# Another order of work in the taps' stage: distances, relus and copies on ScalarE, hats and gathers on TensorE

## The edit

On ScalarE, the relu of chunk 3 goes ahead of the copy of tap 3, and the distances of chunk 4 go ahead of the copy of the products of image 0. On TensorE, `hats(5)` and the x half of `hats(6)` go ahead of the first two gathers and the y half behind them; `gather(4)` goes ahead of `x_hats(8)`; `y_hats(8)` goes directly behind `x_hats(8)`, ahead of `gather(5)` and `gather(6)`. No instruction that computes is added or taken away. `wait_ge(lo_ready, 7)` is new as a written line, `wait_ge(hi_ready, K2)` is gone.

```diff
@@ TensorE
             hats(4)
+            hats(5)
+            pe.wait_ge(lo_ready, 7)
+            x_hats(6)
             pe.wait_ge(z_ready, 2)
             gather(0)
             gather(1)
-            hats(5)
-            hats(6)
+            y_hats(6)
             gather(2)
             gather(3)
             hats(7)
+            gather(4)
             pe.wait_ge(lo_ready, K2)
-            pe.wait_ge(hi_ready, K2)
             x_hats(8)
-            gather(4)
+            y_hats(8)
             gather(5)
             gather(6)
-            y_hats(8)
             gather_direct(7)
@@ ScalarE
             distances(3)
+            whole_hats(3)
             keep_x(3)
-            whole_hats(3)
             keep_x(4)
+            distances(4)
             keep_products(0)
-            distances(4)
             keep_x(5)
             whole_hats(4)
```

## What the kernel has to compute

```
py = dy + ky + hh                     # sampling position of each of the 9 taps
px = dx + kx + ww
sampled = bilinear_gather(x, py, px)  # zero outside the image
y = einsum('ncphw,ocp->nohw', sampled, deform_w)
y = batch_norm(y);  x1 = y * sigmoid(y)
```

## Where the time went without the edit

| what | value |
|---|---|
| time, median of 3 (range) | 78.85 us (78.84 to 79.1) |
| profiled execution: its own time | 78.94 us |
| span of its slowest core (all cores) | 77.1 us (76.1 to 77.1) |
| busy share of the span: PE, PEld, DVE, ACT, POOL | 88%, 57%, 73%, 64%, 32% |
| granted TensorE clock, mean of each core | 0.995 to 1.0 of full speed |
| L1092 DVE, product of the hats | 9 times, 1220 ns each |
| L870 ACT, copy of the x hat | 9 times, 594 ns each |
| L333 POOL, low half of a hat | 7 times, 672 ns each; 7.3 us idle before them |

### Profiler output for the unedited kernel

The page is one execution under the profiler, slowest core; times in us unless marked ns, Lnnn a source line. Parts: engine busy times, 40 slices in busy tenths (PEclk is TensorE's granted clock), DMA queues, the critical chain, the costliest instruction groups (busy, mean ns, idle before and its releaser), DMA issues.

```text
span 77.1 us, 1304 instructions; the slowest of 8 cores (76.1 to 77.1 us)
## 1 busy us (share of the span) xinstructions
PE 67.9 (88%) x432; PEld 43.7 (57%) x432; DVE 56.0 (73%) x106; ACT 49.1 (64%) x102; POOL 24.8 (32%) x49
## 2 busy tenths in 40 slices
PE   5999989659599999999799987989999998997950
PEld 2333756436264558774676845758887674854510
DVE  4353888993955149598999999999997468369620
ACT  1577599795361172999899996869943269129500
POOL 7930007572899640343000004334123005002200
PEclk9999999999999999999999999999999999999999
DMA  1899998950000000014434000000000000000001
GB/s 18 222 168 295 287 266 154 185 71 10 0 0 0 4 0 0 0 39 100 112 68 102 0 0 0 0 4 0 8 0 0 0 0 0 0 0 0 0 0 34
DMA packets 2902, 4.14 MB, mean 54 GB/s; under 512 B 880, under 2 KB 2448, under 8 KB 2768
## 3 DMA queue, kind: packets, MB, share of 16 engines
q1 hardware_dynamic: 2704, 4.00, 23.1%
q10 hardware_dynamic: 192, 0.06, 0.3%
HBM read 3.21 MB, written 0.07 MB: 43 GB/s over the span
## 4 chain that ended last, share of the span: by engine, by line
PE 57%; DVE 14%; issue 13%; ACT 10%; POOL 2%; POOLq 1%; DVEq 0%; ACTq 0%
PE PSUM L634 7%; PE PSUM L433 5%; PE PSUM L514 5%; DVE HST L1143 4%; PE PSUM L483 4%; PE PSUM L836 3%; PE PSUM L444 3%; PE PSUM L790 3%; PE PSUM L474 3%; PE PSUM L612 3%; PE PSUM L502 3%; PE PSUM L818 2%; PE PSUM L594 2%; DVE MN L1186 2%; PE PSUM L828 2%
## 5 line engine op out<-in xcount | busy, mean ns | idle before, releaser
L1092 DVE TENSOR_TENSOR MB<-PSUM,WX 128x1024 f32<-128x1024 f32 x9 | 10.6, 1220 | 3.3 <-ACT WX L870 2.5
L1143 DVE TENSOR_TENSOR_SCAN HST<-DA,DBX 128x512 f32<-128x512 f32 x10 | 12.4, 1237 | 0.5 <-ACT DA L946 0.3
L634 PE MATMUL PSUM<-HC,WIDE 128*128 128x256 f32 x40 | 10.2, 382 | 0.0
L612 PE MATMUL PSUM<-BC,SELBC 128*128 128x256 bf16 x40 | 6.8, 273 | 1.4 <-DVE DBX L1129 0.5
L634 PEld LDWEIGHTS PSUM<-HC,WIDE 128*128 128x128 f32 x40 | 6.9, 190 | 1.0 <-DVE HC L1159 0.2
L870 ACT ACTIVATE WX<-PSUM 128x512 f32<-128x512 f32 x9 | 5.2, 594 | 3.1 <-PE PSUM L474 3.0
L333 POOL TENSOR_TENSOR HS<-AB,HS 64x256 f16<-64x256 f32 x7 | 4.6, 672 | 7.3 <-DVE HS L1083 7.1
L1129 DVE TENSOR_TENSOR DBX<-PSUM,U 128x512 f32<-128x512 f32 x10 | 6.7, 666 | 0.0
L433 PE MATMUL PSUM<-WARM 128*128 128x512 bf16 x14 | 5.7, 524 | 0.9 <-POOL WARM L309 0.9
L1154 DVE TENSOR_TENSOR HC<-HST,PSUM 128x512 f32<-128x512 f32 x9 | 6.1, 674 | 0.0
L612 PEld LDWEIGHTS PSUM<-BC,SELBC 128*128 128x128 f16 x40 | 3.4, 97 | 4.5 <-DVE HC L1154 1.2
(11 more groups left out here) (197 smaller groups left out, 149.4 us busy)
## 6 DMA issues: line engine op xcount, KB each, us to landing
WIDE<-in_wide SPq DMA_DIRECT2D x1, 1216.0 KB, 10.5
SMALLW<-in_small SPq DMA_DIRECT2D x1, 416.0 KB, 12.2
DTG<-DT SPq DMA_DIRECT2D x6, 64.0 KB, 2.0
U<-UP SPq DMA_DIRECT2D x6, 64.0 KB, 2.1
SELBC<-in_selbc SPq DMA_DIRECT2D x1, 256.0 KB, 12.2
FIRST<-in_first SPq DMA_DIRECT2D x1, 252.0 KB, 3.0
SELXY<-in_selxy SPq DMA_DIRECT2D x1, 192.0 KB, 3.9
SELPH<-in_selph SPq DMA_DIRECT2D x1, 192.0 KB, 4.2
```

The source lines that it names most:

```text
L612: mm = pe.matmul(bank(to)[:, j * L:(j + 1) * L], SELBC[:, SJ * t + SU * u + j, :], scan_order(BC[:, g, :], g), start=True, stop=True)
L634: mm = pe.matmul(to, WIDE[:, W_SUMC if g < NG else W_SUMH, :], scan_order(HC[:, n % 2, j, :], g), start=(n == 0 and j == 0), stop=last)
L1092: dve.tensor_tensor(MB[:, t % M_RING, :, :], bank(HAT_BANKS[t % 2] + 1, 2).rearrange("p (c n) -> p c n", c=NC2), WX[:, t % 2, :].unsqueeze ...
L1143: dve.tensor_tensor_scan(HST[:, i, :, :].rearrange("p s n -> p (s n)"), DA[:, n % DA_RING, :, :].rearrange("p s n -> p (s n)"), DBX[:, i, ...
```

## Forecast, written ahead of the run

The prediction took the taps' stage to be bound by a loop through ScalarE, GpSimd, TensorE and VectorE. Hat 7 1.19 us earlier, less 0.1 us for turns, gave some 1.1 us: 78.85 - 1.1 = 77.75 us, likely 77.4 to 78.35.

## Measured

New time over old: 0.9871, so faster.

| what | before | after |
|---|---|---|
| time, median of 4 runs each (range) | 78.84 us (78.79 to 79.1) | 77.89 us (77.75 to 77.97) |
| ratio, 95% interval | | 0.9871 (0.9844 to 0.9897) |
| profiled execution: own time, span of its slowest core | 78.94, 77.1 us | 77.75, 76.0 us |
| busy TensorE, VectorE, ScalarE | 67.9, 56.0, 49.1 us | 67.8, 56.1, 49.0 us |
| granted TensorE clock of a core | 0.995 to 1.0 | 0.998 to 1.0 |

By the medians the kernel is 0.95 us faster. By the ratio, which is not formed from the medians, it is 1.02 us, and the interval of the ratio makes it 0.81 to 1.23 us. No engine works less: what went is waiting. The kernel after has one written line more in TensorE's part, so every line behind it has a number one larger (L870 is now L871); the hats and gathers (L474, L483, L514, L502) stand above it and keep theirs.

What follows compares the result with a forecast made beforehand.

Steps and rivals of the forecast that it cites:

- A relu 1 us earlier gives low halves 1 us earlier: ScalarE and GpSimd, chunk 3: relu from 15.02 to about 14.05 us, cast at 14.96, low halves of taps 5 and 6 at 16.3 and 16.95.
- VectorE's product as a part of the loop that binds the stage: Taps' stage: the loop includes VectorE's product; tap 5's product starts at about 17.65 us, without its 1.24 us wait before 18.82.
- Hats 5 no longer stand behind two gathers that wait for a copy: TensorE: hats 5 go ahead of two gathers waiting for image 0's products' copy, so tap 5's copy comes at about 17.0 us.
- Chunk 4 follows: relu at 17.5, hat 7 at 19.86, 1.19 us earlier: ScalarE's chunk 4 relu moves from 18.69 to 17.5 us, tap 7's low half ends at 19.75, TensorE's hat 7 starts at 19.86.
- 0.1 us lost to added turns between hats and gathers: TensorE: added turns between hats and gathers were estimated to cost 0.1 us.
- What is won there reaches the end: First layer's output is on the path to the end, so some 1.1 us should go from the total.
- The way to a slower time, x_hats(6) waiting ahead of gathers that could run: TensorE: late tap-3 copy delays products, x_hats(6) waits for GpSimd, about a microsecond of gathers precedes hat 7: 79.4 us; slower: 0.04.

## Afterwards

### Why the prediction was right

The main cause of the 0.95 us: TensorE waits 1.13 us less (0.45 instead of 1.58 us) between hat 3 and hat 7, the spreading of the x hats of taps 3 and 7, since the relu of chunk 3 runs ahead of the copy of tap 3 on ScalarE and, together with that, hats 5 run ahead of gathers 0 and 1 on TensorE. With these two moves alone the kernel took 77.86 us, ratio 0.988 (0.9831 to 0.993), as with the whole change (77.89 us, 0.9871). The relu's move alone gave a ratio of 0.9975 (0.9952 to 0.9999), the hats' move alone 0.999 (0.9961 to 1.0019). In the stretch from hat 3 to hat 7 the two bring 0.22 and 0.14 us one by one, and 1.12 us together.

The waits show why the two need each other. Hats 5 ahead of gathers 0 and 1 put 1.0 us of gathers behind hats 5, where TensorE used to wait 0.81 us for tap 7's low half: hat 7 then comes 3.51 us behind hat 5, all of it work, and tap 7's low half is there (at about 19.65 us) before that work ends (at 19.88 us). But this move alone only turns the two waits, 0.77 and 0.81 us, into one of 1.41 us for tap 5's low half. The earlier relu shortens that one to 0.45 us. The relu alone can't: TensorE stands at gather 0 until the copy of the products is there (a wait of 0.56 us), and then waits the same 0.81 us before hat 7.

Point by point:

- **A relu 1 us earlier gives low halves 1 us earlier.** It held: GpSimd's cast started at 14.89 us (forecast 14.96, before 15.92). The copy of tap 3 now waits behind the relu, and starts 0.57 instead of 0.42 us behind hat 3 (14.61 and 14.53 us), but this costs nothing: VectorE takes the products of taps 1 to 5 without a gap (row below: start us, us, engine, line, out<-in, count). The relu's 0.72 us on the trace is also what the Trainium skill gives ("ScalarE: Activation LUTs", section "What ACT_TABLE_LOAD costs"): by its formula for an activation whose bias is a pointer operand, as this one's is, 280 ns and 0.833 ns for each of the 512 elements, an estimate of 0.71 us, with an overlap of about 93 ns with the next one; the trace has 0.09 us.

```profile
12.90 5.86 DVE L1093 TENSOR_TENSOR MB<-PSUM,WX 128x1024 f32<-128x1024 f32 x5 [0.30 <-ACT WX L871]
```

- **VectorE's product as a part of the loop that binds the stage.** The forecast that VectorE takes the product of tap 5 at 17.65 us, without its wait of 1.24 us, held: by the row above the product started at about 17.6 us. But the product is fed by the loop and does not close it: no wait of a matmul between hat 3 and hat 7 ended with a product, and with the relu's and the hats' move alone the product of tap 6 started at 19.21 instead of 19.04 us, while hat 7 stayed 5.82 us behind hat 3.
- **Hats 5 no longer stand behind two gathers that wait for a copy.** It held: hat 5 came at 16.37 us instead of 17.76. With the relu's move but the old order on TensorE, the low half of tap 5 was ready at about 16.3 us and hat 5 still started only at 17.53, behind a wait of 0.56 us at gather 0 and 1.0 us of gathers. The Trainium skill says it as a rule ("PSUM — Partial Sum Buffer", section "Engine vs sequencer instructions"): the queues of the other engines are strictly first in, first out, and matmuls start in program order. The trace agrees: hats 5, whose input was ready, stood for 1.2 us behind gathers 0 and 1, first behind the wait of gather 0 and then while both ran.
- **Chunk 4 follows: relu at 17.5, hat 7 at 19.86, 1.19 us earlier.** Measured 17.37 and 19.88 us. Of the 1.17 us between the two traces 0.07 were there before the change acts (hat 3 at 14.04 against 14.11 us), so the stage itself won 1.10 us. The forecast let tap 7's low half set the start of hat 7; measured, the low half was there at about 19.65 us and TensorE's own work set it.
- **0.1 us lost to added turns between hats and gathers.** This step was wrong: the change adds no turn. Counted by the diff, TensorE changes seven times between hats and gathers from hat 3 to `gather_direct(7)`, before as after, so no run here shows what a turn costs. From hat 7 to the weights' products behind the last gather it is 5.57 us before and 5.58 us after. That the forecast of 1.1 us still fits the traces so closely is in part luck, as two slips cancel: 1.10 - 0.01 measured against 1.19 - 0.1 forecast.
- **What is won there reaches the end.** It held for the trace: 50.48 us from the weights' products to the end of the span before (77.1 - 26.62), 50.54 after (76.0 - 25.46). The medians differ by 0.95 us, and 1.1 lies within the interval of 0.81 to 1.23 us that the ratio gives.
- **The way to a slower time, x_hats(6) waiting ahead of gathers that could run.** It didn't come: `x_hats(6)` started at 17.02 us, right behind hats 5, without idle time.

The prediction told the whole change as one path and didn't price its parts, and the parts are not alike. The order of hats 8 and gathers 4 to 6 brings nothing, because the last product, done at 25.38 us before, wasn't what TensorE waited for: from hat 7 to the weights' products it takes 5.57 to 5.59 us with either order, and without this move and that of chunk 4's distances the kernel took 77.93 us, ratio 0.9876 (0.983 to 0.9922). Nor does `x_hats(6)` ahead of the gathers bring anything: left out as well, the kernel took 77.86 us. The distances of chunk 4 ahead of the products' copy bring nothing in the whole change, and harm without the hats' move: with both moves on ScalarE and the old order on TensorE the copy starts at 16.62 us, gather 0 waits 1.14 us for it, and the kernel takes 79.42 us, ratio 1.0072 (1.0046 to 1.0098). With the relu's move alone the copy started at 15.88 us and the wait was 0.56 us.

### What to carry to other kernels

In a loop through several in-order engines, list for the busiest one each wait of the stretch with its releaser, and ask of each move on another engine which instruction at the head of the queue will meet the result. An earlier producer is worth only what the consumer's queue lets through, and an earlier consumer only what the producer has ready; so try such a pair together before either is dropped as useless: here 0.22 and 0.14 us alone, 1.12 us as a pair. Then take the parts out one by one: three of the five moves of this change brought nothing that the runs could show.

### What the runs showed that was not expected

- The length of the stage is almost a pure sum. In eight kernels with four different orders on TensorE, its time from hat 3 to hat 7 (the spreading of the x hats of taps 3 and 7) is TensorE's idle time plus 5.35 to 5.39 us of work, and it repeats within 0.03 us on all eight cores, while the interval of a ratio is some 0.2 us or more to either side.
- A wait can be the same size in a worse place. The wait before hat 7 is 0.81 us in the kernel before, with the relu's move alone, and with both moves on ScalarE alone, though the three start hats 5 at 17.76, 17.53 and 18.27 us: it hangs on the loop from hats 5 over the copy of tap 5 and chunk 4's relu to the low half of tap 7, and moves as a whole with hats 5: hat 7 comes 3.29, 3.29 and 3.30 us behind hat 5.
- TensorE's busy share went from 88% to 89% of the span while its busy time stayed at 67.9 and 67.8 us.
